# Spreading the reciprocal denominators of first-order attention through DRAM instead of TensorE, with the output weighed on GpSimd

## The edit

For 7 of the 8 pairs of each batch element the reciprocal denominators no longer go through TensorE. The DMA queue of SyncE stores them to a DRAM buffer (four stores of 2 x 256 values), waits for that, and loads each head's row of 1024 values broadcast over 64 partitions of an SBUF tile (`inv_rows`, two of them in turn). GpSimd multiplies `z` by that tile. The last pair of each batch element keeps the spread matmuls and the multiply on VectorE. The loop that loads the weights on SyncE's queue is unrolled, with each pair's store and load behind the weights of a later pair.

```diff
--- before.py
+++ after.py
@@ -2622,9 +2622,12 @@
         pj = [m.sb(f"p{j}", [P, CH, P]) for j in range(2)]
         rd = m.sb("rd", [P, QW])
         z = m.sb("z", [P, NP, T])
+        inv_rows = [m.sb(f"inv_rows{n}", [P, T]) for n in range(2)]
+        inv_dram = [nc.dram_tensor(f"{name}_inv{n}", (2, T), F32, kind="Internal").ap() for n in range(2)]
         X = [m.ps(f"X{n}", [P, 2 * CW]) for n in range(4)]
         chunks = lambda x: x[:].rearrange("p (c n) -> p c n", n=P)
         SMALL = X[3][:, CW:2 * CW]
+        last_pair = lambda n: isinstance(n, int) and n % NP == NP - 1
         mm = {n: m.sem(f"{n}_mm") for n in ("q", "kv", "k", "s", "v", "norm", "v_part", "den", "small", "kt", "spread", "out", "over")}
         (loaded, set_, q_read, k_copied, k_read, v_read, v_part_read, kt_read, rooted, st_step, k_summed, p0_read, p1_read,
          longest_read, small_read, den_read, over_read, inverted, den_inv, q_scaled, out_read, prod_ready) = [m.sem(n) for n in (
@@ -2633,6 +2636,8 @@
              "out_read", "prod_ready")]
         w_loaded = [early.w_loaded, m.sem("w1_loaded")]
         biased = m.sem("biased")
+        inv_stored, weighed = m.sem("inv_stored"), m.sem("weighed")
+        inv_loaded = [m.sem(f"inv{n}_loaded") for n in range(2)]
         halves = lambda x: [x[:, c * CW:(c + 1) * CW] for c in range(2)]
         tail = Tail(m, core, [y.rearrange("p (t d) -> p t d", d=D) for y in halves(X[2]) + halves(X[1])],
                     [t.rearrange("p (k n) -> p k n", k=KT) for t in halves(X[0]) + halves(X[3])], 2, ((0, 1, 2, 3), (4, 5), (6,), (7,)))
@@ -2649,15 +2654,27 @@
             for dst, src in CONST:
                 sp.dma_start(dst[:], A[src].rearrange("h p n -> p h n") if src.endswith("wo") else A[src]).then_inc(loaded, 16)
             weights(1, 1)
-            for b in range(B):
-                with sp.Fori(0, NP // 2 - 1) as i:
-                    for u in range(2):
-                        sp.wait_ge(mm["v"], i * 2 + b * NP + u + 1)
-                        weights(u, i * 2 + u + 2)
-                if b < B - 1:
-                    for u in range(2):
-                        sp.wait_ge(mm["v"], (b + 1) * NP - 1 + u)
-                        weights(u, u)
+
+            def spread_inverse(n):
+
+                k = n - n // NP
+                sp.wait_ge(den_inv, n + 1)
+                if k >= 2:
+                    sp.wait_ge(inv_loaded[k % 2], 32 * (k // 2))
+                for u in range(4):
+                    sp.dma_start(inv_dram[k % 2][:, u * QW:(u + 1) * QW], rd[32 * u:32 * u + 2, :]).then_inc(inv_stored, 16)
+                sp.wait_ge(inv_stored, 64 * (k + 1))
+                if k >= 2:
+                    sp.wait_ge(weighed, k - 1)
+                for j in range(2):
+                    sp.dma_start(inv_rows[k % 2][DL * j:DL * j + DL, :], inv_dram[k % 2][j:j + 1, :].broadcast_to([DL, T])).then_inc(inv_loaded[k % 2], 16)
+
+            for n in range(NI):
+                if n + 2 < NI:
+                    sp.wait_ge(mm["v"], n + 1)
+                    weights(n % 2, (n + 2) % NP)
+                if n and not last_pair(n - 1):
+                    spread_inverse(n - 1)
 
         @block.tensor
         def _(pe):
@@ -2679,7 +2696,8 @@
                     project(X[0], 0).then_inc(mm["q"], 1)
                 if isinstance(n, int) and n in (NP, NI):
                     pe.wait_ge(out_read, n)
-                    pe.wait_ge(over_read, n)
+                    pe.wait_ge(over_read, n // NP)
+                    pe.wait_ge(weighed, n - n // NP)
                     for u in range(HALF):
                         y = tail.ys[u]
                         for t in range(2):
@@ -2692,7 +2710,7 @@
                 if has_this:
                     pe.wait_ge(kt_read, n + 1)
                     pe.wait_ge(v_read, n + 1)
-                    past(pe, over_read, n)
+                    past(pe, den_read, n)
                     for c in range(CH - 1):
                         ins = nc.tensor.matmul(chunks(X[1])[:, c, :], kd[:, c, :], va[par][:, c, :], start=True, stop=True)
                     ins.then_inc(mm["kv"], 1)
@@ -2762,6 +2780,7 @@
                             ins = nc.tensor.matmul(chunks(X[2])[hj, c, :], va[par][:, c, hj], pj[j][:, c, :],
                                                    start=False, stop=c % (CH // 2) == CH // 2 - 1, skip_group_check=True)
                     ins.then_inc(mm["out"], 1)
+                if has_this and last_pair(n):
                     pe.wait_ge(den_inv, n + 1)
                     for u in range(4):
                         ins = nc.tensor.matmul(X[1][:, u * QW:(u + 1) * QW], spread_of[:, u, :], rd[:], start=True, stop=True)
@@ -2850,7 +2869,9 @@
                     V.tensor_reduce(longest[:], X[3][:, 0:CW], X_AXIS, ALU.max).then_inc(longest_read, 1)
                 if has_this:
                     dve.wait_ge(mm["den"], n + 1)
-                    past(dve, mm["over"], n)
+                    past(dve, inv_stored, (n - (n // NP if isinstance(n, int) else b)) * 64)
+                    if isinstance(n, int) and n == NP:
+                        dve.wait_ge(mm["over"], 1)
                     V.tensor_tensor(rd[:], X[1][:, 0:QW], count[:], ALU.add).then_inc(den_read, 1)
                 if has_this or has_next:
                     dve.wait_ge(mm["small"], n + 2)
@@ -2876,8 +2897,9 @@
                     hp = n % NP if isinstance(n, int) else n - b * NP
                     zn = z[:, bass.ds(hp, 1), :].rearrange("p o (c n) -> p (o c) n", n=P)
                     V.tensor_tensor(zn, chunks(X[2]), along(v_sum[:], P), ALU.add).then_inc(out_read, 1)
+                if has_this and last_pair(n):
                     dve.wait_ge(out_read, n + 1)
-                    dve.wait_ge(mm["over"], n + 1)
+                    dve.wait_ge(mm["over"], n // NP + 1)
                     V.tensor_tensor(zn, zn, chunks(X[1]), ALU.mult).then_inc(over_read, 1)
             pair_turns(dve, turn, 1)
 
@@ -2896,6 +2918,13 @@
                     pool.wait_ge(k_summed, n + 2)
                     past(pool, mm["den"], n + 1)
                     nc.gpsimd.tensor_tensor(prod[:], k_sum[:], qs[1 - par][:], ALU.mult).then_inc(prod_ready, 1)
+                if has_this and not last_pair(n):
+                    bb = n // NP if isinstance(n, int) else b
+                    pool.wait_ge(out_read, n + 1)
+                    at = (par + bb) % 2
+                    pool.wait_ge(inv_loaded[at], (half + (0 if bb and not par else 1)) * 32)
+                    zn = z[:, bass.ds(n % NP if isinstance(n, int) else n - bb * NP, 1), :].rearrange("p o n -> p (o n)")
+                    nc.gpsimd.tensor_tensor(zn, zn, inv_rows[at][:], ALU.mult).then_inc(weighed, 1)
             pair_turns(pool, turn, 1)
             for b in (1, 2, 3):
                 tail.root(pool, b)
```

## The program it belongs to

```python
def _fastmax_causal_p1(q, k, v):
    qn = jnp.max(jnp.linalg.norm(q, axis=-1), axis=-1)[..., None, None]
    kn = jnp.max(jnp.linalg.norm(k, axis=-1), axis=-1)[..., None, None]
    q = LIM * q / qn
    k = LIM * k / kn
    n = q.shape[2]
    kv = jnp.cumsum(k[..., :, None] * v[..., None, :], axis=2)
    num = A0 * jnp.cumsum(v, axis=2) + A1 * jnp.einsum('bhnd,bhnde->bhne', q, kv)
    ksum = jnp.cumsum(k, axis=2)
    den = A0 * jnp.arange(1, n + 1, dtype=q.dtype) + A1 * jnp.einsum('bhnd,bhnd->bhn', q, ksum)
    return num / den[..., None]
...
q, k, v = (heads(Wq), heads(Wk), heads(Wv))
vh = _fastmax_causal_p1(q, k, v)
vh = vh.transpose(0, 2, 1, 3).reshape(b, n, H * D_HEAD)
return vh @ Wo.T + bo
```

## Baseline

| | |
|---|---|
| time, median of 3 | 2734.89 us |
| span of the profiled execution | 2735.9 us |
| TensorE matmul busy | 2439.1 us (89%) |
| TensorE weight load busy | 1691.4 us (62%) |
| VectorE busy | 1440.3 us (53%) |
| ScalarE busy | 949.2 us (35%) |
| GpSimd busy | 495.7 us (18%) |
| 2190 to 2370 us, 180 us inside this stage: TensorE matmul busy | 179.60 us |
| the same stretch: VectorE, ScalarE, GpSimd busy | 105.37, 45.45, 18.86 us |
| the same stretch: granted TensorE clock, DMA share | 1.00, 0.06 |

### Its profile

The page is one execution under the profiler, slowest core; times in us unless marked ns, Lnnn a source line. Parts: engine busy times, 40 slices in busy tenths (PEclk is TensorE's granted clock), DMA queues, the critical chain, the costliest instruction groups (busy, mean ns, idle before and its releaser), DMA issues. The chain is left out here.

```text
span 2735.9 us, 36341 instructions
## 1 busy us (share of the span) xinstructions
PE 2439.1 (89%) x14269; PEld 1691.4 (62%) x14277; DVE 1440.3 (53%) x2475; ACT 949.2 (35%) x1801; POOL 495.7 (18%) x422
## 2 busy tenths in 40 slices
PE   6987777879889979979999998889999799999888
PEld 4665655423225868846667667757777577777764
DVE  8996979387773321136564663641110455455543
ACT  4453667226654213233442431311111322122132
POOL 3342320320001123310100101122221311001010
PEclk8998989979999879999999999779999899999999
DMA  3003100354420056532322220312231300000000
GB/s 114 1 1 124 47 32 1 70 134 64 65 41 18 6 206 229 194 104 73 98 73 59 85 79 1 134 29 104 93 75 52 104 18 17 13 18 12 1 33 31
DMA packets 77659, 181.47 MB, mean 66 GB/s; under 512 B 16935, under 2 KB 41128, under 8 KB 71945
## 3 DMA queue, kind: packets, MB, share of 16 engines
q1 hardware_dynamic: 64596, 126.74, 16.5%
q0 software_dynamic: 10368, 50.01, 5.4%
q10 hardware_dynamic: 2542, 2.62, 0.3%
HBM read 149.51 MB, written 25.43 MB: 64 GB/s over the span
## 5 line engine op out<-in xcount | busy, mean ns | idle before, releaser
L1643 PE MATMUL L_ffn_h_ps<-L_ffn_xgT,L_ffn_w 128*128 128x512 f32 (+2 forms) x992 | 233.4, 392 | 5.1 <-DVE L_ffn_xgT L1726 4.0
L1655 PE MATMUL L_ffn_y_ps<-L_ffn_w,L_ffn_h 128*128 128x256 f32 x1008 | 222.5, 380 | 4.8 <-issue 3.9
L1701 ACT ACTIVATE L_ffn_h<-L_ffn_h_ps,L_ffn_w 128x640 f32<-128x640 f32 (+2 forms) x184 | 102.0, 555 | 347.0 <-PE L_ffn_h_ps L1643 335.3
L525 DVE TENSOR_REDUCE L_attn_neg<-L_attn_Y 128x1 f32<-128x512 f32 (+3 forms) x304 | 187.5, 658 | 55.5 <-PE L_attn_Y L398 54.1
L1655 PEld LDWEIGHTS L_ffn_y_ps<-L_ffn_w,L_ffn_h 128*128 128x128 f32 x1008 | 189.7, 190 | 33.1 <-issue 8.3
L1643 PEld LDWEIGHTS L_ffn_h_ps<-L_ffn_xgT,L_ffn_w 128*128 128x128 f32 x992 | 154.6, 193 | 83.3 <-issue 68.0
L495 ACT ACTIVATE L_attn_room<-L_attn_Y 128x1024 f32<-128x1024 f32 (+1 forms) x192 | 147.6, 814 | 80.6 <-PE L_attn_Y L449 79.9
L398 PE MATMUL L_attn_Y<-L_attn_K,L_attn_Q 104*128 104x512 bf16 (+3 forms) x384 | 119.4, 362 | 37.2 <-DVE L_attn_neg L525 28.2
L1735 DVE TENSOR_TENSOR L_ffn_yg<-L_ffn_y_ps,L_ffn_w 128x256 f32<-128x256 f32 x63 | 26.8, 425 | 223.5 <-PE L_ffn_y_ps L1655 223.5
L1726 DVE COPY L_ffn_xgT<-L_ffn_t_ps 128x256 f32<-128x256 f32 x63 | 24.6, 421 | 214.6 <-PE L_ffn_t_ps L1630 206.4
L1776 POOL DMA_INDIRECT token_outputs<-L_ffn_yg,puts x63 | 62.0, 983 | 325.3 <-DVE L_ffn_yg L1735 325.3
(11 more groups left out here) (589 smaller groups left out, 5115.6 us busy)
## 6 DMA issues: line engine op xcount, KB each, us to landing
L_ffn_w<-in_L_ffn_w SPq DMA_DIRECT2D x8, 2180.0 KB
L_attn_bc<-decays SPq DMA_DIRECT2D x32, 512.0 KB, 5.9
L_attn_bp<-decays SPq DMA_DIRECT2D x32, 256.0 KB, 6.7
L_attn_Q<-L_attn_q_parts SPq DMA_DIRECT2D x48, 128.0 KB, 4.6
L_attn_K<-L_attn_k_parts SPq DMA_DIRECT2D x48, 128.0 KB, 6.6
L_attn_first_w<-in_L_attn_w SPq DMA_DIRECT2D x8, 640.0 KB
L_attn_w<-in_L_attn_w SPq DMA_DIRECT2D x8, 640.0 KB, 4.0
L_attn_v_all<-zero SPq DMA_DIRECT2D x1, 4096.0 KB, 22.7
```

The costliest lines, as they stand in the source:

```text
L525: nc.vector.tensor_reduce(neg[:, c, j0:j0 + heads, tt], R[n % 2][:, 0:heads * width(tt, c)].rearrange("p (h k) -> p h k", h=heads), X_AXIS ...
L1643: ins = nc.tensor.matmul(h_ps[f % 2][:, lo // CW, 0:hi - lo], w1[g % NB][:, kt, f * P:(f + 1) * P], xgT[u][:, kt, lo:hi], start=kt == 0, s ...
L1655: ins = nc.tensor.matmul(y_ps[k % 2][:], h[:, f, t * P:(t + 1) * P], w2[g % NB][:, f, :], start=f == 0, stop=f == FT - 1)
L1701: nc.scalar.activation(h[:, f, 0:n], h_ps[f % 2][:].rearrange("p c n -> p (c n)")[:, 0:n], func, bias=b1[g % NB][:, f:f + 1]).then_inc(sem ...
```

## A guess before measuring

TensorE was taken to bound the stage: 2734.9 us less 24.6 us (14 x 1.76), with a little given back, gives 2711 us, range 2705 to 2721 us.

## On the chip

The kernel now needs 0.96% less time.

The changed kernel takes 2708.68 us (median of 4 runs, 2708.01 to 2709.57) against 2734.76 us before: ratio 0.9904, 95% interval 0.9886 to 0.9921.

What follows compares the result with a forecast made beforehand.

Steps and rivals of the forecast that it cites:

- The projection moves up by the spread's 1.76 us a turn, 24.6 us in all.: On TensorE at the turn's end, the next pair's query projection starts 1.76 us earlier in 14 turns: 24.6 us.
- Store, broadcast load and weighing are off the path.: On the DMA queue and GpSimd: the weighing ends by about 2305, before GpSimd's next product near 2313.
- The rows are in place 9 to 14 us after the reciprocal.: Store and broadcast load: rows near 2298 to 2303, estimated from a same-size row copy landing in 6.7 us.
- a slack of about 8 us: On GpSimd, between the weighing's end by about 2305 and its next product near 2313: about 8 us.
- The weighing may slow the state additions by 0 to 0.5 us a turn: On VectorE's twelve running-state additions: shared memory access with GpSimd's weighing may cost the path 0 to 0.5 us a turn.
- the strongest slower case: VectorE stands still in the state chain for the weighing's whole 2.35 us: 8 us more, 2743 us; slower by over 0.5%: 0.03.
- VectorE loses a multiply that is off the path.: On VectorE in the changed turns: the multiply dropped there was not on the path; no gain was counted for it.
- A little is given back.: Over the whole kernel: a little of the 24.6 us gain is lost again, giving 2711 us.
- the named point: The likeliest time forecast for the whole changed kernel: 2711 us.

## Looking back

### Why the prediction was right, and where it missed

The main cause of the gain is TensorE's own time for the spread matmuls. TensorE has no gap to speak of in these turns (60.66 us busy of 60.70 us in a stretch of the changed kernel, at a granted clock of 1.00), so what it no longer does shortens the turn one for one: 1.73 us in each of 13 turns, 363.98 to 341.54 us, and 1.83 us in the last. That is 24.3 of the 26.1 us. With the matmuls alone put back, VectorE's multiply still out, the 13 turns took 363.96 us again.

- *The projection moves up by the spread's 1.76 us a turn, 24.6 us in all.* Right in the step and, but for 0.3 us, in the size: 1.73 us in 13 turns and 1.83 us in the last, 24.3 us.
- *Store, broadcast load and weighing are off the path.* Right. With all three left out, the 13 turns took 341.47 us against 341.54 us. GpSimd is slower than VectorE at this multiply, 2.36 us against 1.22 us, and it costs nothing, because only the batch element's output projection waits for it. The Trainium skill ("GPSIMD Engine Reference", section 4.1, Engine selection) advises VectorE for such elementwise work and names GpSimd as about twice as slow for two inputs; the trace agrees on the ratio, 1.9, but here that ratio is not on the path.
- *The rows are in place 9 to 14 us after the reciprocal.* Too slow: 7.1 us (2285.01 to 2292.11). The broadcast load of 256 KB lands in 3.9 us, not in the 6.7 us of the row copies that the estimate was made from. A nearer row stood in the trace of the kernel before: another attention of the program loads rows broadcast over 32 partitions from DRAM, 128 KB in 2.8 us. The miss had no effect: GpSimd was done 14.1 us before its next product, where the forecast had a slack of about 8 us.
- *The weighing may slow the state additions by 0 to 0.5 us a turn, and in the strongest slower case hold VectorE for all of its 2.35 us.* It took nothing: the additions took 2.87 us before, after, and in the last turn, where the weighing lay on them for 1.76 us. This is not because the two engines never meet. Moved onto VectorE's running sum of k (a scan), the weighing took 4.29 us instead of 2.36 us, while the scan that had started first stayed at 2.29 us. The Trainium skill ("SBUF — State Buffer", section Who interferes with whom) says that a VectorE instruction with two SBUF inputs contends with a GpSimd instruction that reads SBUF, and that one with at most one SBUF input outside the two-port modes does not. The same page (section Summary: rules for kernel authors) says that the second of the two to issue is blocked until the first finishes. The trace agrees: the additions read one operand from SBUF and one from PSUM, the scan reads both from SBUF, and the 1.93 us that the weighing lost are most of the 2.13 us that the scan still had to run. No run changed only the place of an operand.
- *VectorE loses a multiply that is off the path.* Wrong for one of the 14 pairs, and this is the step that failed. In the last turn there is no next pair to project, so TensorE came to the state matmuls at once and stood 1.48 us until that multiply had read the bank that they write. The change removed the wait as well, 1.64 us with its handover: with the spread put back and the multiply left out, TensorE did not wait there. With the spread and the multiply put back for this pair alone, the last turn took 24.25 us against 20.65 us, and the wait of 1.5 us was back.
- *A little is given back.* It was not. Besides the wait, the two profiles differ in two places that no run ties to the change. From its state matmuls on, the last turn ran at a mean granted clock of 0.91 in the profile after and 0.70 in that before, and was 3.7 us shorter; this stretch took 18.75 to 22.43 us over six profiles, and 21.37 us in a run that only held GpSimd's weighing back and left TensorE's program as in the changed kernel. The first turn was 2.35 us longer after: the scan took 4.48 us instead of 2.77 us beside GpSimd's bias addition, TensorE stood 0.93 us longer for what follows it, and the next projection took 1.43 us longer at a lower granted clock. The first turn took 15.02 us with store, load and weighing left out, but 15.10 us with them in place for 13 pairs, and up to 17.57 us in other profiles. How much of the timed 26.1 us these two places make up, besides 24.3 + 1.6 = 25.9 us, stays open. The 95% interval of the timed gain reaches from 21.6 to 31.2 us, so the time alone could not have shown the missed wait, and that it came within 2.3 us of the named point is in part luck.

### What to carry to other kernels

When one engine is busy without gaps through a loop, price a change by what leaves that engine, and count the turns in which the work lies on the path one by one: the last turn of a pipelined loop has no next item in it, and waits that are hidden elsewhere show there. A reciprocal or scale that has to be spread over partitions can go through DRAM and a broadcast load when its reader comes late; here it was ready 7.1 us after it was computed, and the slower engine could apply it without a cost to the turns. Before work is put on GpSimd, look at which VectorE instruction runs beside it and which of the two starts first.

### What the runs showed of the hardware

- GpSimd and VectorE hold each other up on some instructions, and the one that starts second pays: 4.29 instead of 2.36 us for GpSimd's multiply behind the scan, 4.48 instead of 2.29 us for the scan behind GpSimd's addition.
- The last turn leaves TensorE idle for 3.5 us while VectorE adds the state, and what follows ran at a mixed clock that differed from run to run: the 14 state products took 1.81 us in the profile after, at a granted clock of 0.97 between 2550 and 2560 us, and 3.33 us in that before, at 0.50 between 2570 and 2580 us, the lower of the two levels (1.2 against 2.4 GHz).
- With the same code the part of the program ahead of this stage took between 2156.45 and 2164.47 us over six profiles, 8 us, while the 14 turns from the 2nd to the 16th copy of q repeated to 0.07 us in the four kernels without the spread in them, and to 0.02 us in the two with it. A small effect in a long program is read from its own stretch, not from the total.
